# Partial sums of a combined quad copied out of PSUM by ScalarE, and a threshold summed by a ones-matmul

## What was changed

Banks a and b of each quad, after m5 and m2, are copied by ScalarE into two tiles in SBUF (`fold`), and TensorE's m3 and m4 wait for these copies (`s_copy`). VectorE adds the two copies, subtracts the sum from bank c into the second tile, and adds both tiles to `xr`; TensorE's m7, which accumulates onto c, waits for VectorE's read of c (`s_part`). In quad 1, `prep(2)` and `prep(3)` stand between these operations, and the last weight difference is made in one piece ahead of the quads instead of in two. The sum of |W2| over partitions is a matmul with ones, put in front of `mm1` step 74; it writes a column of the PSUM bank of step 78, VectorE copies it, and step 78 waits for that.

```diff
--- before.py
+++ after.py
@@ -44,6 +44,7 @@
 CUTS = [slice(0, 512), slice(512, 1024)]
 PRODUCTS = ["m1", "m5", "m2", "m6", "m3", "m4", "m7"]
 NQ = M // 2
+N_TOT2 = 74
 QUADS = list(range(1, NQ))
 W2_ORDER = list(range(3, NP)) + [0, 1, 2]
 
@@ -114,7 +115,6 @@
     out_t = nc.dram_tensor("out", [T, D], F32, kind="ExternalOutput")
 
     scr_yw = nc.dram_tensor("scr_yw", [T, D], F32)
-    scr_t = nc.dram_tensor("scr_t", [128, 1], F32)
 
     cur = [16512]
 
@@ -198,6 +198,7 @@
     b2_bc = at("b2_bc", D, F32, a_R)
     bs = [at("bs0", 16 * 512, FP8, a_XT + 16384), at("bs1", 16 * 512, FP8, a_XT),
           at("bs2", 16 * 512, FP8, a_XT + 8192)]
+    fold = [at(f"fold{i}", 512, F32, a_H0 + 12288 + 2048 * i) for i in range(2)]
     as_ = [at(f"as{i}", 16 * 128, BF16, a_H0 + 4096 * i) for i in range(3)]
     w2h = w2q8.ap().rearrange("p (i j n d) -> p j n i d", i=16, j=2, n=2, d=512)
     h0t = h[0].ap().rearrange("p (k i j t) -> p k j i t", k=4, i=16, j=2, t=128)
@@ -251,7 +252,6 @@
     thr = small("thr", 8)
     onesf = small("onesf", 128)
     dump = small("dump", 2)
-    tb = small("tb", 128)
 
     nc.const_aps.register(F32, 0.0, cst[:, 0:1])
     nc.const_aps.register(F32, 1.0, cst[:, 1:2])
@@ -300,8 +300,6 @@
         d_g2 = [sem(f"d_g2_{i}") for i in range(8)]
         d_p2 = [sem(f"d_p2_{i}") for i in range(3)]
         d_yw = [sem(f"d_yw{i}") for i in range(2)]
-        d_tot = sem("d_tot")
-        d_tb = sem("d_tb")
         d_bias = sem("d_bias")
         d_xy = [sem(f"d_xy{i}") for i in range(4)]
         d_out = [sem(f"d_out{i}") for i in range(4)]
@@ -342,6 +340,9 @@
         s_tot1 = sem("s_tot1")
         s_tot2 = sem("s_tot2")
         s_sc = sem("s_sc")
+        s_thr2 = sem("s_thr2")
+        s_copy = sem("s_copy")
+        s_fold = sem("s_fold")
         s_q1 = sem("s_q1")
         s_q2 = sem("s_q2")
         s_mm1 = sem("s_mm1")
@@ -434,10 +435,6 @@
                     load_w2_sum(i)
                 load_w2(0)
                 load_w2(1)
-                sy.wait_ge(s_tot2, 1)
-                sy.dma_start(scr_t.ap(), tot[:, 1:2]).then_inc(d_tot, 16)
-                sy.wait_ge(d_tot, 16)
-                sy.dma_start(tb[:, :], bc_row(scr_t, 0, 128, 128)).then_inc(d_tb, 16)
                 for n in range(2, NP - 3):
                     load_w2(n)
 
@@ -688,6 +685,17 @@
                             abs2(done)
                             done += 1
 
+                def copy_partial(q, i, name, bank):
+                    ac.wait_ge(s_mm2, products_done(q, name))
+                    ac.activation(fold[i][:, :], quad_banks(q)[bank], AF.Copy, bias=0.0,
+                                  scale=1.0).then_inc(s_copy, 1)
+
+                for q in QUADS:
+                    if q >= 2:
+                        ac.wait_ge(s_fold, q - 1)
+                    copy_partial(q, 0, "m5", "a")
+                    copy_partial(q, 1, "m2", "b")
+
             @blk.vector
             def _(dv):
                 dv.memset(cst[:, 0:1], 0.0)
@@ -884,8 +892,8 @@
 
                 dv.wait_ge(s_ab2, NP)
                 dv.tensor_reduce(tot[:, 1:2], ab2[:, :], AX.X, ALU.add).then_inc(s_tot2, 1)
-                dv.wait_ge(d_tb, 16)
-                dv.tensor_reduce(tot[:, 2:3], tb[:, :], AX.X, ALU.add)
+                dv.wait_ge(s_sc, 2)
+                dv.tensor_copy(tot[:, 2:3], pA[(N_TOT2 + 4) % 8][:, 0:1]).then_inc(s_thr2, 1)
                 dv.drain()
                 set_threshold(tot[:, 2:3], 4)
                 for p in range(NP):
@@ -943,18 +951,17 @@
                     x11, x12 = xr[i1][:, lo], xr[i1][:, hi]
                     x21, x22 = xr[i2][:, lo], xr[i2][:, hi]
 
-                    dv.wait_ge(s_mm2, products_done(q, "m5"))
-                    dv.tensor_tensor(x11, x11, bank["a"], ALU.subtract)
-                    dv.tensor_tensor(x22, x22, bank["a"], ALU.subtract).then_inc(s_part, 1)
-                    dv.drain()
-                    dv.tensor_tensor(x22, x22, bank["c"], ALU.add).then_inc(s_part, 1)
+                    dv.wait_ge(s_copy, 2 * q)
+                    dv.tensor_tensor(fold[0][:, :], fold[0][:, :], fold[1][:, :], ALU.add)
+                    dv.drain()
+                    dv.tensor_tensor(fold[1][:, :], bank["c"], fold[0][:, :],
+                                     ALU.subtract).then_inc(s_part, 1)
                     if q == 1:
-                        b_sum(w2h[:, 1, 0, :, :], w2h[:, 1, 0, :, :], w2h[:, 0, 0, :, :],
-                              ALU.subtract, 1, 2).then_inc(s_bs, 1)
-                    dv.wait_ge(s_mm2, products_done(q, "m2"))
-                    dv.tensor_tensor(x11, x11, bank["b"], ALU.subtract)
-                    dv.drain()
-                    dv.tensor_tensor(x22, x22, bank["b"], ALU.subtract).then_inc(s_part, 1)
+                        prep(2)
+                        prep(3)
+                    dv.drain()
+                    dv.tensor_tensor(x11, x11, fold[0][:, :], ALU.subtract)
+                    dv.tensor_tensor(x22, x22, fold[1][:, :], ALU.add).then_inc(s_fold, 1)
                     if q + 1 < NQ:
                         a_sums_12(q + 1)
                         a_sums_rest(q + 1)
@@ -998,9 +1005,7 @@
                 direct_out(1, 0, 4)
                 a_sums_rest(1)
                 b_sum(w2h[:, 1, 0, :, :], w2h[:, 1, 0, :, :], w2h[:, 0, 0, :, :], ALU.subtract,
-                      0, 2).then_inc(s_bs, 1)
-                prep(2)
-                prep(3)
+                      0, 1).then_inc(s_bs, 1)
                 for q in QUADS:
                     quad(q)
 
@@ -1166,6 +1171,13 @@
                         te.wait_ge(s_yWev, M)
                     if n >= 8:
                         te.wait_ge(s_gelu, n - 7)
+                    if n == N_TOT2:
+                        te.wait_ge(s_gelu, n - 3)
+                        te.wait_ge(s_tot2, 1)
+                        te.matmul(pA[(n + 4) % 8][:, 0:1], onesf[:, :], tot[:, 1:2],
+                                  start=True, stop=True).then_inc(s_sc, 1)
+                    if n == N_TOT2 + 4:
+                        te.wait_ge(s_thr2, 1)
                     x3 = xT[:, b * 4096:(b + 1) * 4096].rearrange("p (c k t) -> p k c t", c=4, k=8)
                     for k in range(8):
                         inst = te.matmul(pA[n % 8],
@@ -1192,7 +1204,7 @@
                 def quad(q):
                     bank = quad_banks(q)
                     t1, t2 = 2 * q, 2 * q + 1
-                    n_as, n_part = 5 * (q - 1), 3 * (q - 1)
+                    n_as = 5 * (q - 1)
                     if q == 1:
                         te.wait_ge(s_gelu, NB * NF)
                     elif q == 2:
@@ -1209,15 +1221,16 @@
                     product(bank["b"], halves_of(as_[2], 128), w2h[:, 0, 0, :, :])
                     te.wait_ge(s_as, n_as + 4)
                     product(bank["d"], h_half(t2, 0), halves_of(bs[1], 512))
-                    te.wait_ge(s_part, n_part + 1)
+                    te.wait_ge(s_copy, 2 * q - 1)
                     if q == 1:
                         te.wait_ge(s_bs, 4)
                     product(bank["a"], h_half(t1, 0), w2h[:, 0, 1, :, :], onto=True)
-                    te.wait_ge(s_part, n_part + 3)
+                    te.wait_ge(s_copy, 2 * q)
                     if q == 1:
-                        te.wait_ge(s_bs, 6)
+                        te.wait_ge(s_bs, 5)
                     product(bank["b"], h_half(t2, 1), w2h[:, 1, 0, :, :], onto=True)
                     te.wait_ge(s_as, n_as + 5)
+                    te.wait_ge(s_part, q)
                     product(bank["c"], h_half(t1, 1), halves_of(bs[2], 512), onto=True)
 
                 for b in range(NB):
```

## The computation

```python
def _ternary(w):
    scale = jnp.maximum(jnp.mean(jnp.abs(w)), 1e-08)
    w_t = jnp.clip(jnp.round(w / scale), -1.0, 1.0)
    return w + jax.lax.stop_gradient(w_t - w)
...
h = jnp.einsum('bsd,fd->bsf', x, _ternary(W1)) + b1      # 2048 tokens a core, 1024 -> 4096
h = jax.nn.gelu(h, approximate=False)
out = jnp.einsum('bsf,df->bsd', h, _ternary(W2)) + b2    # 4096 -> 1024
...
x = x + attn_ref(xn, ...) + ffn_ref(xn, W1, b1, W2, b2)
```

## Baseline

| what | value |
|---|---|
| time, median of 3 runs | 586.3 us (585.97 to 633.89) |
| profiled execution, its own time | 585.78 us |
| span of its slowest core | 583.9 us (cores 579.2 to 583.9) |
| TensorE busy | 554.4 us, 95% |
| VectorE busy | 382.9 us, 66% |
| ScalarE busy | 232.3 us, 40% |
| chain that ended last | PE 81%, DVE 8%, DVEq 3%, DMA 3%, issue 2%, ACT 2% |

### One profiled run, no edit

The page is one execution under the profiler, slowest core; times in us unless marked ns, Lnnn a source line. Parts: engine busy times, 40 slices in busy tenths (PEclk is TensorE's granted clock), DMA queues, the critical chain, the costliest instruction groups (busy, mean ns, idle before and its releaser), DMA issues.

```text
span 583.9 us, 8867 instructions; the slowest of 8 cores (579.2 to 583.9 us)
## 1 busy us (share of the span) xinstructions
PE 554.4 (95%) x3306; PEld 279.1 (48%) x3306; DVE 382.9 (66%) x526; ACT 232.3 (40%) x301; POOL 19.5 (3%) x34
## 2 busy tenths in 40 slices
PE   5788999999999999999999999999696999999997
PEld 1475777776444444444444444444242444444443
DVE  6688888864999300000089999959948785966852
ACT  3678899987434777776434334100000000000000
POOL 6000000001000000000000000000000000000000
PEclk9799999999999999999999999999897999999999
DMA  8989989778688465570018944222046145053211
GB/s 195 205 251 322 316 279 309 262 232 292 243 313 292 144 211 185 194 272 4 6 72 271 312 154 131 72 109 108 1 123 237 72 145 216 3 214 116 101 73 72
DMA packets 21625, 104.01 MB, mean 178 GB/s; under 512 B 2982, under 2 KB 3110, under 8 KB 14672
## 3 DMA queue, kind: packets, MB, share of 16 engines
q1 hardware_dynamic: 18004, 92.10, 47.9%
q0 software_dynamic: 3280, 11.27, 6.4%
q10 hardware_dynamic: 300, 0.09, 0.1%
HBM read 89.04 MB, written 16.78 MB: 181 GB/s over the span
## 4 chain that ended last, share of the span: by engine, by line
PE 81%; DVE 8%; DVEq 3%; DMA 3%; issue 2%; ACT 2%; SPq 0%; ACTq 0%
PE pQ L1171 9%; PE pY L1171 9%; PE pX L1171 9%; PE pW L1171 9%; PE pW L1077 7%; PE pW L1187 7%; PE pQ L1187 6%; PE pX L1187 5%; PE pY L1053 5%; PE pY L1187 4%; PE pQ L1180 2%; DMA yr<-scr_yw 2%; DVE w2q L903 2%; PE pQ L1095 1%; PE pY L1180 1%
## 5 line engine op out<-in xcount | busy, mean ns | idle before, releaser
L1171 PE MATMUL pQ<-xT,w1q 128*128 128x512 bf16 x256 | 57.9, 379 | 0.6 <-DVE w1q L867 0.6
L1171 PE MATMUL pY<-xT,w1q 128*128 128x512 bf16 x256 | 57.9, 379 | 0.0
L1171 PE MATMUL pW<-xT,w1q 128*128 128x512 bf16 x256 | 57.9, 379 | 0.0
L1171 PE MATMUL pX<-xT,w1q 128*128 128x512 bf16 x256 | 57.9, 379 | 0.0
L1077 PE MATMUL pW<-woT,yT 128*128 128x512 bf16 x240 | 54.2, 379 | 0.3 <-ACT yws L609 0.3
L886 DVE TENSOR_REDUCE tot<-ab 128x1 f32<-128x16 f32 x1 | 0.2, 169 | 76.5 <-ACT junk L680 76.5
L786 DVE TENSOR_TENSOR u<-xn,gm 128x1024 bf16<-128x1024 bf16 x80 | 49.5, 684 | 0.2 <-ACT xn L560 0.2
L1053 PE MATMUL pY<-PP,u 128*128 128x128 bf16 x640 | 40.3, 225 | 0.9 <-ACT yT L602 0.9
L1171 PEld LDWEIGHTS pQ<-xT,w1q 128*128 128x128 fp8e4 x256 | 25.0, 98 | 31.0 <-issue 1.1
L1171 PEld LDWEIGHTS pX<-xT,w1q 128*128 128x128 fp8e4 x256 | 25.1, 98 | 30.2
L1171 PEld LDWEIGHTS pW<-xT,w1q 128*128 128x128 fp8e4 x256 | 25.1, 98 | 30.2
(11 more groups left out here) (171 smaller groups left out, 804.4 us busy)
## 6 DMA issues: line engine op xcount, KB each, us to landing
kr<-w SPq DMA_DIRECT2D x20, 1024.0 KB, 5.6
p<-w SPq DMA_DIRECT2D x13, 1024.0 KB, 6.9
g<-w SPq DMA_DIRECT2D x9, 1024.0 KB, 9.4
gx<-x SPq DMA_DIRECT2D x16, 512.0 KB, 7.1
scr_yw<-yws POOLq DMA_DIRECT2D x16, 512.0 KB, 8.2
xr<-x SPq DMA_DIRECT2D x16, 512.0 KB, 4.5
yr<-scr_yw SPq DMA_DIRECT2D x16, 512.0 KB, 5.7
out<-yr SPq DMA_DIRECT2D x15, 512.0 KB, 2.8
```

Source lines behind the costliest of these rows:

```text
L1171: inst = te.matmul(pA[n % 8], w1q8[:, f * 1024 + k * 128:f * 1024 + (k + 1) * 128], x3[:, k, :, :], start=(k == 0), stop=(k == 7))
```

## Expected

From the combined quads on, TensorE was taken to bound the kernel, except where VectorE holds it up in quads 1 and 2. Quad 1 loses 7 us, quad 2 and the threshold give nothing: 586.3 - 7 = 579.3 us, range 576 to 582.5.

## On the chip

Run time went down by 1.2%.

The change takes the kernel from 586.16 to 579.23 us (medians of four runs each; 578.48 to 579.54 after). The ratio is 0.9881, 95% interval 0.9862 to 0.9900: 1.2% faster.

The account below looks back on a forecast made before the run.

Parts of the forecast that it names:

- ledger: The forecast's account by quad: quad 1 loses 7 us, quad 2 gives nothing, the threshold counts zero; sum 579.3 us.
- quad 1 would lose its stops: Quad 1, third and seventh product: ScalarE's copy and the fold come in time, so stops and slow clock, 7.0 us, go.
- the fold, ready near 413: Quad 1: VectorE's fold is ready near 413, ahead of TensorE's seventh product at 417.
- a stop of about 4.6 us: Quad 2, seventh product: TensorE arrives near 442 and needs the fold at about 446.7, so some 4.6 us of stop remain.
- about 2.5 us of slow clock: Quad 2, behind the remaining stop at the seventh product: matmuls at the slow clock cost about 2.5 us more.
- 0.7 us of waiting for the first operand sum: TensorE, otherwise 7 us ahead on the way to quad 2, perhaps waits 0.7 us for the first operand sum.
- quad 1's 7 us: Quad 1's cost of stops and slow clock, 4.0 + 1.8 + 1.2 = 7.0 us, all said to go.
- quad 2 gives nothing: Quad 2, which cost 5.1 + 2.6 = 7.7 us: a stop and slow clock remain at its seventh product, so no gain.
- 9.5 us wait of VectorE for a DMA: VectorE's wait for the loads of tiles 4 and 5, said to stay, with VectorE reaching quad 2 near 445.4 again.
- The threshold: VectorE's 21.6 us threshold wait shrinks to about 5, but the lead goes idle before direct outputs: counted zero.

## Review

### Why the prediction was right, and where its ledger was not

The prediction said 579.3 us; the median is 579.23, and the change is 1.2% faster.

**The main cause.** In quad 2 TensorE could not go on before VectorE had prepared tiles 4 and 5, which stand ahead of its part of quad 2 and whose loads hold it until about 445.5 us on the slowest core in both kernels. Before, the third product of quad 2 waited for VectorE's read of its bank behind that and started at 446.83; after, ScalarE's copies let the third and fourth product (7.07 us for 32 matmuls) go ahead, and only the seventh waits, until 447.21, for VectorE's sum of the copies and its read of bank c (the fold). With quad 1 left as it was and only the quads from 2 on changed, the kernel took 580.00 us against 586.60 (ratio 0.9876): the gain is there, and all of it lies ahead of quad 3, as from there to the end of the span it is 124.2 to 124.3 us in all three kernels. With quad 1 changed alone it took 586.12 us (ratio 0.9988): the gain is not there.

**The path.** The prediction said that quad 1 would lose its stops, as the fold, ready near 413, would come ahead of the seventh product at 417: the fold ended at 414.2, and that product started at 418.25. It said that a stop of about 4.6 us with about 2.5 us of slow clock would remain at quad 2's seventh product, and that the fold would let it go near 446.7. The trace after shows 4.13 us, 6.32 - 3.62 = 2.7 us and 447.21. It allowed perhaps 0.7 us of waiting for the first operand sum; it was 0.33.

**The step that failed: where the gain was booked.** The prediction said that quad 1's 7 us go and that quad 2 gives nothing, and summed 586.3 - 7. As lengths in the trace this holds: quad 1 went from 427.73 - 396.35 = 31.4 us to 422.20 - 397.54 = 24.7, quad 2 from 31.9 to 453.36 - 422.20 = 31.2. As causes it does not. With quad 1 changed alone, quad 1 was just as short, and TensorE then stood 11.08 us before quad 2's third product, which started at 446.77: all was given back. So the two entries of the ledger are not the worth of the change in each quad.

**Why the sum was right all the same.** It was not luck: the prediction had followed both engines as far as quad 2's seventh product and had taken its time from VectorE's chain. From there, 446.7 + 3.5 + 2.5 puts the end of quad 2 at 452.7, which is 6.9 us before the 459.62 of the kernel before; measured was 453.36, or 6.3 us before. That is about the worth of the two products (2 x 3.45 = 6.9 us) which went ahead of that point. Two things were chance: that the stop which remained made quad 2 about as long as it had been, so that the gain looked like quad 1's, and that the median came within 0.1 us of the forecast, as the two profiled executions differ by 6.2 us (585.78 to 579.54).

**What the change left.** That the preparations of tiles 4 and 5, with their wait for loads, make the remaining stop was argued from a 9.5 us wait of VectorE for a DMA. That the preparations make it is shown now: with them moved behind quad 2's fold and the operand sums of quad 3, there is no such stop on any core and the kernel takes 572.37 us (ratio 0.9752). How much of that is the wait and how much the 5.4 us of work in the preparations was not tried apart; by the rows the wait of 9.3 us is more than the stop of 4.1.

**The threshold.** The prediction counted it as zero, as VectorE's lead ends in a wait for the direct products. It saves VectorE 21.6 - 4.2 = 17.4 us of waiting, and after the change VectorE stood 16.3 us before the first direct product. With the threshold alone changed the kernel took 586.49 us against 586.60 (ratio 0.9998, 0.9988 to 1.0008).

**The copies themselves.** The prediction gave them no price. The rows of ScalarE after the change, by form, from 395 us to the end (busy us, mean ns of one):

```profile
L690 ACT ACTIVATE fold<-pW 128x512 f32<-128x512 f32 x8 | 4.8, 598 | 112.6 <-PE pW L1199 112.6
L690 ACT ACTIVATE fold<-pQ 128x512 f32<-128x512 f32 x6 | 3.6, 598 | 69.4 <-PE pQ L1199 69.4
```

Each takes 0.60 us, and ScalarE waits before them for TensorE alone. The first one after the Gelus started at 404.70, 0.09 us after the row of its product, 3.62 us from 400.99, had run out. The Trainium skill, "ScalarE: Activation LUTs", section "Table sets: the hidden batching unit", says that copy is in every table set. The trace agrees: its last table load, of 1.28 us, stands at 151.6 us ahead of the first Gelu, and none stands between the Gelus and the copies.

### What to carry to other kernels

When a wait is taken out of a chain, look for the next point on it whose time another chain sets, here a load that another engine has to see land; what is gained ahead of that point comes back as a longer wait there, and the gain is the work that gets past it. Ask of each part of a change what it would be worth alone: two terms can have the same size, and then a sum that comes out right does not show which of them was at work. And a read for which the next products wait is best kept off a queue in which something ahead of it waits for memory: here the change that moved it to an idle engine was worth 6.9 us (586.16 to 579.23), and moving the loads' consumer behind the fold a further 6.9 us (579.23 to 572.37).

### What the runs showed of the hardware

The slow clock after a stop did not grow with the stop here. The windows of the kernel before (first row) and of the one with quad 1 changed alone (second row), both over the first matmuls behind the stop (length, busy us and instructions of PE, PEld, DVE, ACT and POOL, granted clock, DMA share, GB/s):

```profile
446.80:452.00 5.20, 5.17 (x13) 1.85 (x14) 5.12 (x6) 0.00 (x0) 0.00 (x0) 0.52 0.25 102
```

```profile
446.80:452.00 5.20, 5.20 (x15) 1.97 (x16) 5.13 (x6) 0.00 (x0) 0.00 (x0) 0.59 0.43 119
```

The mean granted clock of the stretch, 0.52 and 0.59, is near the lower of its two levels (1.2 of 2.4 GHz) in both. Behind 5.12 us of idle time the 32 matmuls took 9.50 us, and behind 11.08 us they took 9.17, instead of 7.07. Nor did it come after every short stop: after the change, behind 2.69 us of idle time on one core sixteen matmuls took 3.61 us at a granted clock of 1.00, and behind 2.84 us on another 5.12 us at 0.52 over their first 3.2 us. The length of the stop alone did not decide it: in the kernel before, 2.46 us on one core was followed by 8.70 us for 32 matmuls, and 2.79 us on another by 7.07.
